# A decoder layer on one core: cross-attention's probabilities and values kept as float16 halves, and the first unit's output product moved

## What was changed

The value scratch and the tiles of values and probabilities hold a float16 high half and a float16 remainder in place of float32. In the stage that makes the values, VectorE subtracts the high half after ScalarE has written it; in cross-attention, VectorE does the same after ScalarE's copy of the transposed probabilities. PV becomes three products for each pair of 256 columns and batch, with the batches alternating innermost, and waits for VectorE's remainder. In the order of the steps T of the second unit goes to before PV of the first, and PV of the first to after the first rotation and the fourth weight split, still ahead of the third query product. The signals of the two normalisations are now shared, which changes only numbers that are waited for.

```diff
-        vscr = nc.dram_tensor("v_scratch", (T, G * HD_X), F32, kind="Internal").ap()
+        vscr = nc.dram_tensor("v_scratch", (T, G * 2 * HD_X), F16, kind="Internal").ap()
...
-                    nc.scalar.activation(vs[:, (n % 2) * 512:(n % 2 + 1) * 512], bank.of("cv", n)[:, :], ACT.Copy).then_inc(v_s.sem, 1)
+                    nc.scalar.activation(value_half(n, 0), bank.of("cv", n)[:, :].rearrange("p (g d) -> p g d", d=HD_X),
+                                         ACT.Copy).then_inc(v_h.sem, 1)
...
+                if kind == "cv_out":
+                    v.wait_ge(v_h.sem, v_h.at(i, n))
+                    nc.vector.tensor_tensor(value_half(n, 1), bank.of("cv", n)[:, :].rearrange("p (g d) -> p g d", d=HD_X),
+                                            value_half(n, 0), ALU.subtract).then_inc(v_s.sem, 1)
...
-    vt = at("v_x", F0 + 20, [2 * GROUP * HD_X], F32)
+    vt = at("v_x", F0 + 20, [2 * GROUP * 2 * HD_X], F16)
-    pt = at("pt_x", F0 + 28, [2 * 512], F32)
+    pt_h, pt_l = at("pt_x_hi", F0 + 28, [2 * 512], F16), at("pt_x_lo", F0 + 30, [2 * 512], F16)
...
             out = [("w2", tg, 0), ("N", tg, 1), ("q", nxt, 0), ("w2", tg, 1), ("T", tg, 0), ("q", nxt, 1),
-                   ("w2", tg, 2), ("PV", tg, 0), ("rope", nxt, 0), ("w2", tg, 3), ("q", nxt, 2), ("T", tg, 1),
+                   ("w2", tg, 2), ("T", tg, 1), ("rope", nxt, 0), ("w2", tg, 3), ("PV", tg, 0), ("q", nxt, 2),
                    ("rope", nxt, 1), ("q", nxt, 3), ("PV", tg, 1), ("rope", nxt, 2), ("Y", tg, 0),
...
-                    pe.wait_ge(s_pt.sem, s_pt.ring(j, u, 2))
+                    pe.wait_ge(s_pl.sem, s_pl.ring(j, u, 2))
...
-                    pe.wait_ge(s_pt.sem, s_pt.at(i, u))
+                    pe.wait_ge(s_pl.sem, s_pl.at(i, u))
                     pe.wait_ge(s_ol.sem, s_ol.at(i, u - 1))
-                    for b in range(2):
-                        for t in range(2):
-                            rows = slice(b * S, (b + 1) * S)
-                            vc = (tg % 2) * 512 + (2 * n + t) * HD_X
-                            last = nc.tensor.matmul(psO[b][:, t * 256:(t + 1) * 256], vt[rows, vc:vc + HD_X],
-                                                    pt[rows, n * 512 + t * 256:n * 512 + (t + 1) * 256], start=True, stop=True)
+                    for t in range(2):
+                        vc, pc = (tg % 2) * 1024 + (2 * n + t) * 256, n * 512 + t * 256
+                        for term, (a, p_) in enumerate(((0, pt_h), (0, pt_l), (1, pt_h))):
+                            for b in range(2):
+                                rows = slice(b * S, (b + 1) * S)
+                                last = nc.tensor.matmul(psO[b][:, t * 256:(t + 1) * 256], vt[rows, vc + a * HD_X:vc + (a + 1) * HD_X],
+                                                        p_[rows, pc:pc + 256], start=(term == 0), stop=(term == 2))
...
-                    nc.scalar.activation(pt[:, n * 512:(n + 1) * 512], psS[n][:, :], ACT.Copy).then_inc(s_pt.sem, 1)
+                    nc.scalar.activation(pt_h[:, n * 512:(n + 1) * 512], psS[n][:, :], ACT.Copy).then_inc(s_pt.sem, 1)
...
+                if kind == "T":
+                    u = 2 * tg + n
+                    sl = slice(n * 512, (n + 1) * 512)
+                    v.wait_ge(s_pt.sem, s_pt.at(i, u))
+                    nc.vector.tensor_tensor(pt_l[:, sl], psS[n][:, :], pt_h[:, sl], ALU.subtract).then_inc(s_pl.sem, 1)
```

More of the change, by code:

```diff
@@ L336, in build @@
         self_attention_and_keys_values(nc, at, io, locals())
+        ln_signals = [Signal(nc, outer, f"ln_{n}") for n in ("xn", "xnT_psum", "xT_hi", "xT_lo")]
         ffn = FfnHead(nc, outer, at, locals())
@@ L364, in self_attention_and_keys_values @@
     ks = at("k_out", LOW + 120, [2 * 2 * GT], F16)
-    vs = at("v_out", LOW + 124, [2 * 512], F32)
+    vs = at("v_out", LOW + 124, [2 * 1024], F16)
     VW = HD_SELF + 1
@@ L407, in self_attention_and_keys_values @@
         k_out = [sig(f"k_stored{r}", 4, 16) for r in range(2)]
-        v_p, v_s = sig("v_psum", 8), sig("v_sbuf", 8)
+        v_p, v_h, v_s = sig("v_psum", 8), sig("v_hi", 8), sig("v_sbuf", 8)
         v_out = [sig(f"v_stored{r}", 4, 16) for r in range(2)]
@@ L544, in batches, with value_half @@
             return ap.rearrange("p (c q) -> p c q", q=S)
+        def value_half(n, a):
+            return vs[:, n % 2 * 1024:(n % 2 + 1) * 1024].rearrange("p (g a d) -> p g a d", a=2, d=HD_X)[:, :, a, :]
         def chunk_place(c):
@@ L622, in step @@
                     settle(sp, m)
-                    sp.dma_start(vscr[bass.ds(i * GT + t * P, P), h * 512:(h + 1) * 512],
-                                 vs[:, (n % 2) * 512:(n % 2 + 1) * 512]).then_inc(v_out[n % 2].sem, 16)
+                    sp.dma_start(vscr[bass.ds(i * GT + t * P, P), h * 1024:(h + 1) * 1024],
+                                 vs[:, (n % 2) * 1024:(n % 2 + 1) * 1024]).then_inc(v_out[n % 2].sem, 16)
             program(sp, step)
@@ L756, in _ @@
         def _(act):
-            start(act, s_xh, s_vh, s_sw, s_rh, s_exp, s_ph, s_ch, w_hi, x_ch, k_sw, k_h, v_s)
+            start(act, s_xh, s_vh, s_sw, s_rh, s_exp, s_ph, s_ch, w_hi, x_ch, k_sw, k_h, v_h)
             def step(i, kind, n, bank, use):
@@ L881, in _ @@
         def _(v):
-            start(v, s_xn, s_xl, s_v32, s_vl, s_t1, s_t2, s_ql, s_mx, s_sub, s_pl, s_ri, s_on, s_cl, s_xr, s_st, x_cl, k_t1, k_l)
+            start(v, s_xn, s_xl, s_v32, s_vl, s_t1, s_t2, s_ql, s_mx, s_sub, s_pl, s_ri, s_on, s_cl, s_xr, s_st, x_cl, k_t1, k_l, v_s)
             def step(i, kind, n, bank, use):
@@ L1027, with __init__ @@
 class Normalise:
-    def __init__(self, nc, ctx, m, xt_h, xt_l, xn, banks, tag):
-        self.nc, self.m, self.xt_h, self.xt_l, self.xn, self.banks = nc, m, xt_h, xt_l, xn, banks
-        self.s_xn, self.s_xp, self.s_xh, self.s_xl = (Signal(nc, ctx, f"{tag}_{n}") for n in ("xn", "xnT_psum", "xT_hi", "xT_lo"))
+    def __init__(self, nc, m, xt_h, xt_l, xn, banks, before):
+        self.nc, self.m, self.xt_h, self.xt_l, self.xn, self.banks, self.before = nc, m, xt_h, xt_l, xn, banks, before
+        self.s_xn, self.s_xp, self.s_xh, self.s_xl = m["ln_signals"]
     def half(self, dst, n):
@@ L1046, in vector @@
             if n >= 2:
-                v.wait_ge(self.s_xp.sem, n - 1)
+                v.wait_ge(self.s_xp.sem, self.before + n - 1)
             self.nc.vector.tensor_scalar(self.xn[:, o:o + D], m["xr"](n), m["mv"][:, 2 * n:2 * n + 1], m["rstd"][:, n:n + 1],
@@ L1050, in vector @@
         if kind == "ln_lo":
-            v.wait_ge(self.s_xh.sem, n + 1)
+            v.wait_ge(self.s_xh.sem, self.before + n + 1)
             self.nc.vector.tensor_tensor(self.half(self.xt_l, n), self.bank(n).rearrange("p (k t) -> p k t", k=KT),
@@ L1056, in scalar @@
         if kind == "lnT":
-            act.wait_ge(self.s_xp.sem, n + 1)
+            act.wait_ge(self.s_xp.sem, self.before + n + 1)
             self.nc.scalar.activation(self.half(self.xt_h, n), self.bank(n).rearrange("p (k t) -> p k t", k=KT),
@@ L1062, in tensor @@
         if kind == "lnT":
-            pe.wait_ge(self.s_xn.sem, n + 1)
+            pe.wait_ge(self.s_xn.sem, self.before + n + 1)
             if n >= 2:
-                pe.wait_ge(self.s_xl.sem, n - 1)
+                pe.wait_ge(self.s_xl.sem, self.before + n - 1)
             for k in range(KT):
@@ L1070, in tensor @@
         if kind == "ready":
-            pe.wait_ge(self.s_xl.sem, n)
+            pe.wait_ge(self.s_xl.sem, self.before + n)
 NGU, NDN = 4, 2
@@ L1092, in __init__ @@
         self.rstd = Rstd(nc, ctx, m, "f_ln", ((0, EARLY), (EARLY, TILES)))
-        self.norm = Normalise(nc, ctx, m, self.xt_h, self.xt_l, at("xn_f", F0 + 32, [2 * D], F32), None, "f_ln")
+        self.norm = Normalise(nc, m, self.xt_h, self.xt_l, at("xn_f", F0 + 32, [2 * D], F32), None, TILES)
         self.io, self.nc = m["io"], nc
@@ L1166, in cross_attention @@
         s_ri, s_nm, s_T, s_pt, s_O = (sig(f"x_{n}", 8) for n in ("inv_sum", "normal", "pT_psum", "pT", "oT_psum"))
+        s_pl = sig("x_pT_lo", 8)
         s_oh, s_ol = sig("x_oT_hi", 16), sig("x_oT_lo", 8)
         s_Y, s_xr, s_st = sig("x_out_psum", 16), sig("x_residual", 16), sig("x_stats", 16)
-        norm = Normalise(nc, ctx, m, xt_h, xt_l, xn, psY, "x_ln")
+        norm = Normalise(nc, m, xt_h, xt_l, xn, psY, 0)
         ffn = m["ffn"]
@@ L1245, in load_kv @@
                              ).then_inc(kv_in[r].sem, 16)
-                sp.dma_start(vt[:, r * 512:(r + 1) * 512].rearrange("p (t d) -> p t d", t=GROUP),
-                             vscr[tg * GT:(tg + 1) * GT, bass.ds(g * HD_X, HD_X)].rearrange("(t p) d -> p t d", p=P)
+                sp.dma_start(vt[:, r * 1024:(r + 1) * 1024].rearrange("p (t d) -> p t d", t=GROUP),
+                             vscr[tg * GT:(tg + 1) * GT, bass.ds(g * 2 * HD_X, 2 * HD_X)].rearrange("(t p) d -> p t d", p=P)
                              ).then_inc(kv_in[r].sem, 16)
@@ L1452, in _ @@
         def _(v):
```

(2 more changed lines are left out.)

## The computation

```python
q = (query @ Wq).reshape(nb, q_len, H, D).transpose(0, 2, 1, 3)
k = (key @ Wk).reshape(nb, q_len, KVH, D).transpose(0, 2, 1, 3)
v = (value @ Wv).reshape(nb, q_len, KVH, D).transpose(0, 2, 1, 3)
# ... rotary embedding of q and k, k and v repeated over the 4 heads of a group
scores = jnp.where(mask == 0, -1e9, q @ k^T / sqrt(D))
attn = softmax(scores)
x = jnp.einsum('bhqk,bhkd->bhqd', attn, v)
return x.transpose(0, 2, 1, 3).reshape(nb, q_len, H * D) @ Wo
```

## Where the time went without the edit

| | |
|---|---|
| median of three runs | 1945.87 us (1944.3 to 1949.35) |
| the profiled execution: its own time, its span | 1945.02 us, 1943.2 us |
| TensorE, products | 1776.6 us busy (91% of the span) |
| TensorE, weight loads | 1320.5 us (68%) |
| VectorE | 1182.0 us (61%) |
| ScalarE | 1115.8 us (57%) |
| GpSimd | 859.5 us (44%) |
| 800 to 1100 us, within cross-attention's loop | TensorE 299.27 of 300 us busy, granted clock 1.00; VectorE 168.82, ScalarE 178.99, GpSimd 142.76 |

### One profiled run, no edit

One profiled execution on the slowest core, in us unless ns is written; L12 is line 12 of the kernel. 1 busy time (PEld: TensorE's weight loads), 2 busy tenths in 40 slices (PEclk: granted clock), 3 DMA queues, 4 the chain that ended last, 5 costly groups with the idle time before them and its releaser, 6 DMA issues. The chain is left out here.

```text
span 1943.2 us, 36039 instructions
## 1 busy us (share of the span) xinstructions
PE 1776.6 (91%) x12048; PEld 1320.5 (68%) x12048; DVE 1182.0 (61%) x1875; ACT 1115.8 (57%) x2845; POOL 859.5 (44%) x662
## 2 busy tenths in 40 slices
PE   4589898889888599999999999999999889999998
PEld 3467677667666477777777777777777655555555
DVE  6356566565653555655455555655456587778876
ACT  2456555656553365566555655566556556666664
POOL 0226335245242154454445544554445326666664
PEclk9679999999889899999999999999999999999999
DMA  6122222222222211102011111102010111111102
GB/s 230 55 90 88 91 81 90 82 89 77 77 88 98 65 33 44 44 14 62 22 43 43 41 34 43 43 11 59 27 43 23 44 55 39 44 43 39 42 0 87
DMA packets 101541, 112.99 MB, mean 58 GB/s; under 512 B 11968, under 2 KB 69952, under 8 KB 100800
## 3 DMA queue, kind: packets, MB, share of 16 engines
q1 hardware_dynamic: 96448, 110.18, 18.1%
q10 hardware_dynamic: 4992, 1.48, 0.3%
HBM read 87.52 MB, written 24.12 MB: 57 GB/s over the span
## 5 line engine op out<-in xcount | busy, mean ns | idle before, releaser
L1406 ACT ACTIVATE pr_x<-psX,mx_x 128x64 f32<-128x64 f32 x512 | 152.8, 325 | 220.5 <-DVE mx_x L1483 220.5
L1447 POOL TENSOR_TENSOR pr_x<-pr_x,rinv_x 128x512 f32<-128x512 f32 x64 | 66.8, 1044 | 401.8 <-DVE rinv_x L1489 401.8
L114 PE MATMUL psX<-xtx_h,wq_h 128*128 128x512 f32 x512 | 213.7, 417 | 3.9 <-issue 3.9
L1438 POOL TENSOR_TENSOR swx<-swx,sinx 128x512 f32<-128x512 f32 x128 | 173.4, 1355 | 92.4 <-ACT swx L1389 90.7
L114 PE MATMUL psX<-wo_h,ot_h 128*128 128x512 f32 x512 | 205.9, 402 | 0.0
L116 PE MATMUL psX<-xtx_h,wq_l 128*128 128x512 f32 x512 | 201.4, 393 | 0.0
L115 PE MATMUL psX<-xtx_l,wq_h 128*128 128x512 f32 x512 | 201.4, 393 | 0.0
L115 PE MATMUL psX<-wo_l,ot_h 128*128 128x512 f32 x512 | 199.8, 390 | 0.0
L116 PE MATMUL psX<-wo_h,ot_l 128*128 128x512 f32 x512 | 199.3, 389 | 0.0
L1441 POOL TENSOR_TENSOR t1x<-t1x,swx 128x512 f32<-128x512 f32 x128 | 179.9, 1405 | 18.7 <-POOL swx L1438 0.4
L1649 PE MATMUL psF<-xtf_h,wgu 128*128 128x512 f16 x448 | 171.1, 382 | 10.4 <-ACT gate_a L1694 3.8
(11 more groups left out here) (208 smaller groups left out, 4985.3 us busy)
## 6 DMA issues: line engine op xcount, KB each, us to landing
w_raw<-in_wv SPq DMA_DIRECT2D x32, 256.0 KB, 3.3
w_raw<-in_wk SPq DMA_DIRECT2D x32, 256.0 KB, 2.9
v_scratch<-v_out SPq DMA_DIRECT2D x32, 256.0 KB, 3.1
k_scratch<-k_out SPq DMA_DIRECT2D x32, 256.0 KB, 2.5
stage_x<-in_wq SPq DMA_DIRECT2D x32, 256.0 KB, 2.7
k_x<-k_scratch SPq DMA_DIRECT2D x32, 256.0 KB, 3.3
v_x<-v_scratch SPq DMA_DIRECT2D x32, 256.0 KB, 3.4
stage_x<-in_wo SPq DMA_DIRECT2D x32, 256.0 KB, 2.7
```

The costliest lines, as they stand in the source:

```text
L114: nc.tensor.matmul(out, wh, xh, start=first, stop=False)
L1406: last = nc.scalar.activation(pr[:, o:o + S], psS[n][:, c * S:(c + 1) * S], ACT.Exp, bias=mx[:, n * 8 + c:n * 8 + c + 1], accum_out=sums[: ...
L1438: nc.gpsimd.tensor_tensor(sw[:, o:o + GT], sw[:, o:o + GT], sinx[:, c:c + GT], ALU.mult).then_inc(s_t2.sem, 1)
```

## A guess before measuring

TensorE's queue was taken to bound the cross-attention loop. The sum was 1945.9 - 36 (shorter output product) + 13 (new wait) + 2 (value evictions), about 1925 us, range 1905 to 1948 us, with 0.80 for faster.

## Measured

New time over old: 1.0028, so close to no change.

The changed kernel takes 1952.09 us (median of 20 runs, 1949.91 to 1954.48); the kernel before took 1947.08 us in as many runs beside it (1943.17 to 1949.57). The ratio is 1.0028 with a 95% interval of 1.0022 to 1.0034: the change makes the kernel 5.0 us slower, where about 21 us less was forecast.

A forecast was written before the change was run, and what follows sets the result against it.

The forecast's parts named there:

- The bound: Cross-attention loop: TensorE never rests, so time is won only by shortening its queue and lost only by making it wait.
- The saving of the output product: Cross-attention loop: the output product falls from about 1.26 to 0.69 us, saving 0.57 us in 64 units, 36 us.
- only some of the old instructions overlap: Old output product: eight float32 instructions would need 1.8 us but cost about 1.26, as neighbours on different row halves overlap.
- The new wait: First unit's output product in 8 sections with output-weight splits: TensorE waits 1.6 us each for VectorE's subtraction, 13 us.
- The value stage: Stage before cross-attention: 32 value evictions hold their banks for a subtraction longer, adding 2 us.
- VectorE's other work: VectorE's additions other than those counted are off the path; no time was added for them.
- The other side that the prediction named: Cross-attention loop: row halves do not overlap in float16, twelve products take 1.38 us, total 1969 us; slower given 0.12.

## Looking back

### Why the prediction was wrong

Forecast were 1925 us (1905 to 1948), and a faster kernel; measured were 1952.1 us against 1947.1 before, slower by 5.0 us. The main cause of the slower kernel is VectorE's subtraction in the stage that makes the values: it lengthened that stage by 9.7 us, more than the cross-attention loop gained (6.3 us). With those 32 subtractions alone left out, the kernel took 1944.8 us, the same as the kernel before within its interval (ratio 0.9997, 0.9987 to 1.0007), and the stage took 512.5 us against 521.6 with them and 511.9 before the change. The two steps of the prediction that failed are the size of the saving (36 us forecast, 19.6 measured) and the size of the cost in that stage (2 us forecast, 9.7 measured); together they are about 24 of the 26 us between the forecast change and the measured one.

**The bound.** The prediction said that in the loop TensorE never rests and that time is won only by shortening its queue and lost only by making it wait. That holds but for one thing. A long wait was sometimes followed by a fall of the granted clock from 1.00 to 0.50, in which TensorE did not wait and yet a query product took 0.43 us in place of 0.23. Among the query products of the loop this cost 1.5 us in the trace after and nothing before.

**The saving of the output product, the term most mis-sized.** Forecast were 0.57 us for each of 64 units, 36 us. The trace has 0.31 us: from the first product's start to the start of the next kind, 1.07 us before and 0.76 us after. Over all 64 units that is 69.5 us before and 49.9 us after, 19.6 us saved. The step that failed took 1.26 us for the old product, with the gaps at its entry and exit in it, and 0.69 us for the new one, without them. The gaps are the same in both, 0.32 us at the entry and a first step of 0.34 in place of 0.23 us behind. Nor did only some of the old instructions overlap, as the prediction had it: all eight started in four pairs, 0.32 us and then 0.22 us apart. The change turned four such steps into six of 0.11 us. That the old pairs, too, were one instruction on each half of the rows fits this, but the trace does not show an instruction's rows.

**The new wait.** Forecast were 1.6 us in 8 sections, 13 us, because a weight split of 1.78 us stands in VectorE's queue ahead of the subtraction. The trace after has that split, and TensorE's waits for the subtraction come to 12.9 us at 8 places, where at the same product it had waited 2.2 us: 10.7 us more. This was right in place and cause, and near in size. With the transposes, the copy and the subtraction put ahead of that split the kernel took 1946.7 us, 5 us less than the changed kernel and not 13: the wait of 12.9 us went, and 7.6 us came up at the next place where VectorE's queue was full, ahead of the second unit's product. The split is long where GpSimd runs beside it: of 32 splits in the trace after, 16 take 1.44 to 1.81 us and end 0.55 us after a GpSimd instruction that ran beside them, and the others take 0.68 to 0.69 us. The prediction took the 1.78 us as given.

**The move of the first unit's product.** The prediction gave it no time of its own. Putting it back cost another 6 us (1958.5 us): the waits for the subtraction rose from 12.9 to 17.8 us, and the time lost to the lower clock from 1.5 to 3.7 us. It is no part of the loss.

**The value stage, the term that decides the sign.** Forecast were 2 us for 32 evictions; 9.7 us were measured. The prediction had the mechanism, that the evictions hold their banks for a subtraction longer, but worked the 2 us out from no row, and it took VectorE's other work to be off the path. In that stage TensorE waits at many places, since its products rotate through three PSUM banks and a bank comes free only when its last reader is done. That reader was ScalarE's copy (0.60 us), and is now the copy and a subtraction of 0.68 us behind it in a queue of its own. TensorE's waits at the values rose from 5.5 to 18.4 us, and other waits fell, by which the stage paid 9.7 us. With the subtraction still in VectorE's queue, but reading another tile so that the copy freed the bank, the stage took 516.1 us: by these traces 5.5 us of the loss are the bank held longer, and up to 3.6 us the fuller queue. The second figure is not exact, since the subtraction took longer in that kernel (28.3 us in all against 21.8).

**The sum.** The five stretches between marks of the two traces give +0.4, +9.7, +2.1, -6.3 and +2.1 us, together the 8.0 us by which the profiled span grew (the medians differ by 5.0). In cross-attention's loop 19.6 us were saved. Given back there were 10.1 us of longer waits ahead of the output products (the first of these waits falls just ahead of the loop), 1.5 us to the lower clock, and 2.1 us in which TensorE waited longer for the feed-forward's first normalisation (7.0 us in place of 4.9); why that one grew was not tried. With the subtraction of the values left out and the transposes put ahead of the weight split, the kernel took 1934.4 us (ratio 0.9954, 0.9940 to 0.9969), 12 us below the kernel before: the shorter product is worth its time once its two costs are gone.

**Left open.** The feed-forward stage, which the change does not touch but for the numbers that it waits for, was 2.1 us longer in the trace after; from the rows of its residual additions, two returns of its loop took 1.1 us more each. In the traces of four of the edited kernels it takes 388.7 to 389.4 us, in those of two others 387.1 and 387.3, and the one of 387.1 has the two longer returns as well. What makes it so was not tried.

The other side that the prediction named, halves of the rows that do not overlap in float16, did not come about: pairs start 0.11 us apart. With the twelve products in batch order in place of alternating batches the kernel took 1970.1 us, 18 us more.

### What to carry to other kernels

To size a shorter piece of work on the busiest engine, take the same two events on either side of it in the old and the new form, with the gaps at entry and exit in both or in neither. When a value is split into a high half and a remainder, count each stage in which the remainder is made: the second reader holds the PSUM bank for the copy's time and its own, and where banks rotate, that is paid in waits of the engine that fills them, 9.7 us for 32 evictions here against 19.6 us that the split saved elsewhere. A wait that stands behind a full queue is not removed by reordering alone: here 7.6 of 12.9 us came back at the next product that needed that queue. Before an instruction's length is taken as given, look at what ran beside it: the weight split of 1.78 us takes 0.69 us when GpSimd rests.

### What the runs showed of the hardware

- Products on different halves of the rows overlap without being neighbours in the program. With the twelve float16 products of a unit in batch order, all six of the first half of the rows ahead of all six of the second, they took 0.99 us, where single file would take 1.3. The Trainium skill, "TensorE: Matmul & The Clock Gate", section "The mechanism", says that products on different row groups run side by side, and the trace agrees (with the halves alternating, six pairs start 0.11 us apart). It also says that products start strictly in program order. The 0.99 us do not fit that: twelve starts lie within 0.79 us (1015.79 to 1016.58), while six in single file and then six more would need eleven steps, or ten if two met, of 0.11 us. The measurement decides.
- The alternation is still worth having: 0.76 us for a unit in place of 0.99, 18 us over the kernel.
- A VectorE subtraction of 128x512 with both inputs in SBUF took 0.67 to 0.69 us with no GpSimd instruction beside it, and otherwise up to 1.81 us: in the traces of before, after and the transposes put ahead, each weight split that took longer than 0.70 us ended 0.55 us after a GpSimd instruction that ran beside it. Subtractions with one input in PSUM took 0.67 to 0.69 us throughout.
- Waits of TensorE of 1.7 us and more among dense products were sometimes followed by a fall of the granted clock to 0.50 for up to about 3 us, which cost up to 1.5 us each time. In the trace after it happened at one of the six such waits in the loop; in the traces of before and of the transposes put ahead, where these waits are 0.5 and 1.0 us at most, it did not happen among the query products.
